# A row of negated maxima, sent by DMA straight from its columns

**Profile.** The page is one execution under the profiler, slowest core; times in us unless marked ns, Lnnn a source line. Parts: engine busy times, 40 slices in busy tenths (PEclk is TensorE's granted clock), DMA queues, the critical chain, the costliest instruction groups (busy, mean ns, idle before and its releaser), DMA issues. The chain is left out here.

```text
span 843.6 us, 27470 instructions
## 1 busy us (share of the span) xinstructions
PE 792.8 (94%) x11069; PEld 499.9 (59%) x11069; DVE 668.6 (79%) x1679; ACT 469.1 (56%) x814; POOL 535.1 (63%) x536
## 2 busy tenths in 40 slices
PE   6799999999999999999999999999999999789994
PEld 2255666566656665656565656656665674467773
DVE  4988888888888888888888888888888732756678
ACT  4346665656666566556655666565665671334442
POOL 5738595768576867686777767676869690113331
PEclk9679999999999999999999999999999999969998
DMA  4620404040404130422033122402143000000001
GB/s 138 136 51 2 90 2 99 2 89 5 96 2 90 23 77 2 89 47 54 19 72 71 30 41 50 87 14 57 34 90 102 27 3 1 1 1 2 0 1 50
DMA packets 18775, 38.91 MB, mean 46 GB/s; under 512 B 2704, under 2 KB 10288, under 8 KB 18544
## 3 DMA queue, kind: packets, MB, share of 16 engines
q1 hardware_dynamic: 16608, 35.68, 19.0%
q10 hardware_dynamic: 2064, 1.70, 0.6%
HBM read 5.53 MB, written 1.05 MB: 8 GB/s over the span
## 5 line engine op out<-in xcount | busy, mean ns | idle before, releaser
L1271 POOL TENSOR_TENSOR prob_lo<-prob 128x512 f16<-128x512 f32 (+1 forms) x480 | 474.1, 1009 | 182.1 <-ACT prob L836 179.1
L836 ACT ACTIVATE prob<-bank 128x512 f32<-128x512 f32 (+1 forms) x576 | 328.2, 573 | 255.3 <-PE bank L576 238.8
L1007 DVE TENSOR_REDUCE part_max<-bank 128x1 f32<-128x512 f32 x384 | 238.4, 683 | 42.8 <-PE bank L526 41.1
L573 PE MATMUL bank<-ops 128*128 128x512 f16 (+3 forms) x640 | 223.0, 348 | 1.8 <-DMA ops<-max_rows 1.0
L576 PE MATMUL bank<-ops 96*128 96x512 f16 (+3 forms) x640 | 221.6, 351 | 0.0
L592 PEld LDWEIGHTS bank<-v_ext,prob 128*128 128x128 bf16 x2176 | 166.2, 99 | 83.2 <-issue 38.6
L592 PE MATMUL bank<-v_ext,prob 128*128 128x65 f16 x2176 | 213.6, 194 | 1.3 <-ACT prob L836 0.7
L593 PE MATMUL bank<-v_ext,prob 128*128 128x64 f16 x2176 | 212.2, 195 | 0.0
L593 PEld LDWEIGHTS bank<-v_ext,prob 128*128 128x128 bf16 x2176 | 157.2, 98 | 33.5 <-issue 0.3
L603 PE MATMUL bank<-v_ext,prob_lo 128*128 128x65 f16 x2176 | 159.8, 194 | 0.9 <-POOL prob_lo L1271 0.8
L1004 DVE CUSTOM_DVE_ANT_0 bank<-bank,mask_qk 128x128 f32<-128x128 f32 (+3 forms) x256 | 117.8, 523 | 11.4 <-PE bank L526 10.4
(11 more groups left out here) (156 smaller groups left out, 1188.5 us busy)
## 6 DMA issues: line engine op xcount, KB each, us to landing
ops<-pair_qk SPq DMA_DIRECT2D x62, 256.0 KB, 5.1
ops<-pair_qk SPq DMA_DIRECT2D x15, 512.0 KB, 4.6
w2T<-pair_qk SPq DMA_DIRECT2D x8, 256.0 KB, 5.6
w1T<-pair_qk SPq DMA_DIRECT2D x7, 256.0 KB, 5.9
w_cur<-w_all ACTq DMA_DIRECT2D x7, 192.0 KB, 2.3
x_sb<-in_L_attn_x_dram SPq DMA_DIRECT2D x4, 256.0 KB, 4.8
oT<-in_L_attn_w_kv_up_dram SPq DMA_DIRECT2D x1, 1024.0 KB, 8.6
ops<-pair_qk SPq DMA_DIRECT2D x8, 128.0 KB, 2.9
```

The costliest lines, as they stand in the source:

```text
L573: nc.tensor.matmul(part, ops[h][:, KA, keys], ops[h][:, QA, qs], start=True, stop=False)
L836: nc.scalar.activation(prob[:, n % RING, 0:width], score_bank[n % 2][:, 0:width], ACT.Exp).then_inc(exps, 1)
L1007: ins = nc.vector.tensor_reduce(part_max[:, t, g:g + 1], src[:, 0:n], AX.X, ALU.max)
L1271: nc.gpsimd.tensor_tensor(prob_lo[:, n % RING, 0:width], src, hi_of(src), ALU.subtract).then_inc(lo_pool, 1)
```

**Timings so far.**

- time, median of 3 runs: 843.67 us (841.74 to 844.8)
- profiled execution: 846.13 us, span 843.6 us
- TensorE busy: 792.8 us, 94%
- VectorE busy: 668.6 us, 79%
- ScalarE busy: 469.1 us, 56%
- GpSimd busy: 535.1 us, 63%
- granted TensorE clock, mean: 0.972

**Reference program.**

```python
latent_kv = x @ w_kv_down
k, v = split(latent_kv @ w_kv_up)          # 16 heads of 64
q = x @ w_q
att = einsum('bqhd,bkhd->bhqk', q, k) * HEAD_SIZE ** -0.5
att = softmax(where(causal, att, -inf))
y = einsum('bhqk,bkhd->bqhd', att, v) @ w_out
x = layernorm(x + y)
logits = x @ Wg.T + bg                     # top 2 of 8 experts, softmax of the two
x = layernorm(x + sum_of_chosen(relu(x @ W1.T + b1) @ W2.T + b2))
```

**Patch.** The row is written by DMA straight from the columns: eight transfers for each half, each of 128 pieces of 2 bytes, one from each partition. The transpose, its PSUM bank, the copy and `max_rows` go, and ScalarE issues no row. SyncE issues all rows; its layout is cut in two, with a half row between the parts at each turn of a phase. A row's semaphore now counts eight transfers for each half, and VectorE waits for the row last sent before it overwrites the columns.

```diff
+ROW_HALF = NT // 2 * DMA
...
+        def send_row(eng, h, half, before):
+
+            eng.wait_ge(max_step, before + 2 * half + 2)
+            for t in range(half * NT // 2, (half + 1) * NT // 2):
+                eng.dma_start(ops[h][MROW:MROW + 1, QB, t * P:(t + 1) * P], neg_max[:, t:t + 1]).then_inc(row_in[h], DMA)
+
...
+                send_row(sp, 1, 0, at(8, 4))
                 if last:
...
-                lay_out(0, for_max[0], for_score[0], k_twin[0])
+                lay_out_for_max(0, for_max[0], k_twin[0])
+                send_row(sp, 1, 1, at(8, 4))
+                lay_out_for_score(0, for_score[0])
+                send_row(sp, 0, 0, at(8, 8))
                 sp.wait_ge(scores, at(UB, UB))
-                lay_out(1, for_max[1], for_score[1], k_twin[1])
+                lay_out_for_max(1, for_max[1], k_twin[1])
+                send_row(sp, 0, 1, at(8, 8))
+                lay_out_for_score(1, for_score[1])
...
-                elif kind == "row":
-
-                    _, h, half = w[:3]
-                    pe.wait_ge(max_step, 8 * (p or 0) + 4 * h + 2 * half + 2)
-                    tiles = slice(half * NT // 2, (half + 1) * NT // 2)
-                    last = nc.tensor.transpose(dst[0:NT // 2, 0:P // 2].bitcast(F16), neg_max[:, tiles], ident16[:, :])
...
-                    pe.wait_ge(row_in[h], (2 * (p + n // UB) + 2) * DMA)
+                    pe.wait_ge(row_in[h], (2 * (p + n // UB) + 2) * ROW_HALF)
...
-                    ins = nc.vector.tensor_copy(max_rows[:, :], src[0:NT // 2, 0:P // 2].bitcast(F16))
...
+                    if w[1] == 1:
+                        dve.wait_ge(row_in[0], (2 * p + half + 1) * ROW_HALF)
+                    elif p > 0:
+                        dve.wait_ge(row_in[1], (2 * (p - 1) + half + 1) * ROW_HALF)
```

More of the change, by code:

```diff
@@ L77 @@
 FOR_MAX, FOR_SCORE = 3 * DMA, 3 * DMA
+ROW_HALF = NT // 2 * DMA
 FIRST_MAX, APART = 9, 3
 ROW_AT = (20, 39)
-ROW_COPY = 2
 V_AT = (6, 7)
@@ L134, with in_banks @@
 Item = namedtuple("Item", "number split work bank turn maxima")
+def in_banks(steps):
+    return [item for row in steps for item in row if item.work[0] != "row"]
 def number(groups, after=()):
-    before = [item for row in after for item in row]
+    before = in_banks(after)
     k, s = len(before), sum(item.work[0] in SPLIT for item in before)
@@ L145, in number @@
         for w in group:
+            if w[0] == "row":
+                row.append(Item(None, s, w, None, None, tuple(maxima)))
+                continue
             if w[0] == "max":
@@ L158, in groups @@
     for item in row:
+        if item.work[0] == "row":
+            continue
         if item.work[0] == "max" and item.work[4] % BATCH:
@@ L194 @@
 LAST_STEPS = number(pair_work(True)[LEAD:], SETUP_STEPS + LEAD_STEPS)
-_body = [item for row in BODY_STEPS for item in row]
+_body = in_banks(BODY_STEPS)
 BODY_N = len(_body)
@@ L198 @@
 BODY_BANK = [sum(item.bank == b for item in _body) for b in range(WORK_BANKS)]
-ALL_BANK = [(PAIRS - 1) * BODY_BANK[b] + sum(item.bank == b for row in SETUP_STEPS + LEAD_STEPS + LAST_STEPS for item in row)
+ALL_BANK = [(PAIRS - 1) * BODY_BANK[b] + sum(item.bank == b for item in in_banks(SETUP_STEPS + LEAD_STEPS + LAST_STEPS))
             for b in range(WORK_BANKS)]
@@ L208, in defer @@
         mine, before = [], held
-        for item in row:
+        for item in in_banks([row]):
             split = item.work[0] in SPLIT
@@ L291, in block_kernel @@
         neg_max = sb("neg_max", [P, NT], F16)
-        max_rows = sb("max_rows", [NT // 2, P], F16)
         recip = sb("recip", [P, 2, TPC])
@@ L405, in _, with lay_out_for_max @@
                 .then_inc(in_small, DMA)
-            def lay_out(h, max_sem, score_sem, twin, cols=slice(0, T)):
+            def lay_out_for_max(h, max_sem, twin, cols=slice(0, T)):
                 r = slice(h * HD, (h + 1) * HD)
@@ L412, in lay_out, with lay_out_for_score @@
                 sp.dma_start(twin[HD:P, cols], pair_qk[r, 2, cols]).then_inc(max_sem, DMA)
+            def lay_out_for_score(h, score_sem, cols=slice(0, T)):
+                r = slice(h * HD, (h + 1) * HD)
                 sp.dma_start(ops[h][HD:P, KA, cols], pair_qk[r, 3, cols]).then_inc(score_sem, DMA)
@@ L415, in lay_out @@
                 sp.dma_start(ops[h][0:HD, KBS, cols], pair_qk[r, 2, cols]).then_inc(score_sem, DMA)
-            def first_row(half):
-                sp.dma_start(ops[0][MROW:MROW + 1, QB, half * T // 2:(half + 1) * T // 2].rearrange("o (t q) -> o t q", t=NT // 2),
-                             max_rows[:, :]).then_inc(row_in[0], DMA)
             for half in range(2):
@@ L425, in _ @@
                         sp.wait_ge(work_free[item.bank], item.turn + 1)
-                lay_out(0, for_max[0] if half else for_max_early, for_score[0] if half else for_score_early, k_twin_first,
-                        slice(half * T // 2, (half + 1) * T // 2))
+                cols = slice(half * T // 2, (half + 1) * T // 2)
+                lay_out_for_max(0, for_max[0] if half else for_max_early, k_twin_first, cols)
+                lay_out_for_score(0, for_score[0] if half else for_score_early, cols)
             sp.wait_ge(consts, CONSTS)
[L429 to L432, removed]
+            for half in range(2):
+                send_row(sp, 0, half, 0)
                 if half == 0:
-                    lay_out(1, for_max[1], for_score[1], k_twin[1])
+                    lay_out_for_max(1, for_max[1], k_twin[1])
+                    lay_out_for_score(1, for_score[1])
             def pair(p, steps, last):
@@ L439, in at @@
                     return p * per + off if isinstance(p, int) else sp.snap(p * per + off)
+                send_row(sp, 1, 0, at(8, 4))
                 if last:
-                    row = place(steps, "row", 1, 0)
+                    row = place(steps, "max", 1, *MAXES[EARLY - 1])
                     sp.wait_ge(work_free[row.bank], at(BODY_BANK[row.bank], row.turn + 1))
                     sp.dma_start(wo_raw, w_out.rearrange("(j p) c -> p j c", p=P)).then_inc(wo_in, DMA)
+                    send_row(sp, 1, 1, at(8, 4))
                     sp.wait_ge(for_max[1], PAIRS * FOR_MAX)
@@ L563, in score @@
                         pe.wait_ge(for_score[h], (p + nxt + 1) * FOR_SCORE)
-                    pe.wait_ge(row_in[h], (2 * (p + nxt) + 1) * DMA)
+                    pe.wait_ge(row_in[h], (2 * (p + nxt) + 1) * ROW_HALF)
                 elif n % NU == MID:
@@ L631, in steps_of @@
                         do_work(whole, item, pair_of(item.work, n))
-            for row in SETUP_STEPS:
-                for item in row:
-                    do_work([0] * WORK_BANKS, item, None)
+            for item in in_banks(SETUP_STEPS):
+                do_work([0] * WORK_BANKS, item, None)
             far = UB + LEAD + 1
@@ L839, in steps_of @@
                 u, k = base(act, p, UB), base(act, p, BODY_N)
[L840 to L846, removed]
                 for i, row in enumerate(rows):
-                    for item in rows[i - ROW_COPY] if i >= ROW_COPY else []:
-                        if item.work[0] == "row" and not is_first(item.work):
-                            row_copy(item)
                     n = first + i
```

**Forecast.** TensorE was taken to bound the attention stage: 843.7 - 15 (transposes and waits gone) + 48 (sixteen second-half waits of likeliest 3 us) = 877 us, a little less for overlapping waits; predicted 873 us, range 846 to 918 us.

**Outcome.** The edit cost 22.8% of the run time.

The kernel after takes 1035.3 us (median of 4 runs, 1030.98 to 1040.78) against 843.54 us before: 1.228 times as long, 95% interval 1.222 to 1.235. The prediction was 873 us, at most 918.

A forecast was written before the change was run, and what follows sets the result against it.

The forecast's parts named there:

- the landing: At each second half row's arrival for the score product: one landing of 2.3 us, counted once after eight issues.
- The other terms of the wait: At each second half: eight SyncE issues of 0.62 to 1.2 us, less 5.3 us until TensorE needs the row.
- ample time for every first half: First half rows in the attention stage: their eight transfers have ample time, so no TensorE wait was priced.
- The gain of 15 us: TensorE's stream: 32 transposes go, with 13.2 us of waits for the negated maxima and overlapping matmul records; worth about 15 us.
- The late score layout: Score layout sent later behind the row; the next pair's first query copy may wait for it, nothing to 10 us.

**Why the prediction was wrong.**

The direction was right, slower; the size was wrong, with 873 us against 1035.3 us, and the range of 846 to 918 us missed it.

- **The main cause: many 2-byte pieces into one partition land slowly.** The negated maxima are sent in half rows, each of eight transfers of 128 pieces. TensorE waited 143.7 us for them, 9.0 us on average at each of 16 half rows, where the kernel before had waited 1.0 us in all. In a stretch without other large transfers a half row's 1024 pieces drained at about 12 ns each: the first of its eight transfers landed 2.8 us after its issue, the last 8.9 us. With the same pieces, issues and order, but each piece in a partition of its own, a transfer landed in 1.8 us instead of 8.0 us, the wait was 20.9 us and the kernel took 885.0 us. With 256 bytes in one run into the same partition it was 1.7 us, 20.0 us and 884.0 us. With 64 pieces in each transfer instead of 128 it was 2.7 us, 33.0 us and 907.8 us.

- **The step that failed: the landing, a term that was mis-sized.** The forecast for each second half took eight issues at 0.62 to 1.2 us and one landing of 2.3 us, the shortest among the layout's transfers in the trace before, and so a wait of 2 to 6.6 us, likeliest 3, or 48 us in all. In the turn looked at, the eighth issue began 5.2 us after the first, near the forecast; its landing took 8.95 us. The error is in pricing a transfer of 128 scattered pieces by rows of the layout's large transfers (128 to 512 KB), and in counting one landing when landings queue up. The other terms of the wait were, if anything, too large: landings are timed from the start of an issue, so the sum counted the last issue twice, and with quick landings only 20 us of waits were left. Nor was there ample time for every first half: the very first one cost 8.7 us.

- **The gain of 15 us wasn't there.** The wait of 13.2 us for the maxima did go with the transposes. But VectorE writes the head outputs (`heads_out`) soon behind the maxima, and TensorE, which no longer waited for the one, waited for the other: 18.7 us at the products that need them or their freed accumulators, where the kernel before waited 0.8 us. The two runs with landings of 1.7 and 1.8 us have these 18.7 us too. That a faster VectorE there would free them was not tried.

- **The expert weights were overlooked.** The new order sends the last half row before SyncE loads the expert weights, and that row can't go before its maxima: the first load was issued at 839.55 us, after the row, and TensorE waited 20.3 us. With the loads ahead of the row the wait was 2.1 us and the kernel took 1024.0 us, 11.3 us less; 5.0 us of wait for that last half row, hidden before, came out behind it.

- **The clock was not counted.** In the stretch from 320 to 340 us, with a wait of 10.4 us in it, TensorE was busy 8.69 of 20 us and its granted clock 0.78 of full speed; in a turn of the kernel before, 18.68 of 20 us at 1.00. Between its two levels, 1.2 and 2.4 GHz, the mean fell from 0.972 to 0.900, and busy time grew by 20.7 us. With the pieces spread over partitions the mean was 0.955 and TensorE busy 796.5 us instead of 813.5 us.

- **The late score layout** was put at nothing to 10 us, by way of the next pair's query copy. The trace after shows no wait of that copy for a transfer, only 7.3 us for the product it copies.

The run with the pieces spread over partitions nearly closes the account. Its profiled span is 39.5 us longer than that of the kernel before (883.1 against 843.6 us). Its waits are 20.9 us for issues and short landings, 15.6 for the weights and 18.7 for the head outputs, less 13.2 for the maxima and 1.8 of waits that were there before, 40.2 us in all; TensorE's busy time grew by 3.7 us, and the other idle time shrank by 4.4 us.

**What to carry to other kernels.**

Price a transfer of small pieces by how many of them land in one partition, not by its bytes: turning a column of 128 partitions into a row by DMA here cost about 12 ns for each 2-byte piece and held up other transfers. The transpose of 0.22 us on TensorE, the copy on VectorE and one transfer of eight runs of 256 bytes, as before, were far cheaper: TensorE waited 13.2 us for the maxima and 1.0 us for the rows. Before a wait is counted as gain, look at what the same engine delivers next, for the wait may only move there. And when work joins an engine's queue in order, check what now stands behind it: a wait put ahead of an independent load delays that load.

**What was not expected of the hardware.**

- Pieces of 2 bytes from 128 partitions into 128 partitions landed in 1.8 us, nearly as fast as one run of 256 bytes (1.7 us); into one partition they took 8.0 us. Whether it is the shared partition, the closeness of the addresses in it, or something that neighbouring partitions share wasn't taken apart.
- The queue's packets took only 4.7% of the DMA engines' time while a half row drained for 13 us: the busy share doesn't show this queue, the time from issue to landing does.
- Other transfers slowed too: the 192 KB load of the next pair's weights on ScalarE's queue took 9.0 us instead of 2.3 us, and 2.2 us again once the pieces were spread. The Trainium skill, "DMA: Bandwidth & Descriptors", section "Back-pressure in remote DMA", says of copies between cores that stalled writes also stall the engine's other queues; this load, on another queue of the same core, behaves alike, though no run here shows that the mechanism is the same.
